# Distance matrix with tokens on partitions, context norms by TensorE, and a skewed read of long rows

## The chip, the cores and the metric

One core of a Trainium2 chip runs the kernel. The metric is the device time of one execution in microseconds (us), lower is better; where several runs were made, their median is given.

## The reference, cut to what matters

For each of 8 samples a context of 77 rows is aligned to a sequence of 512 normalised tokens by dynamic time warping (DTW); the aligned context is added to x, and a quantised two-layer network follows.

```python
def _align_one(small, large):              # small: context (77, 512), large: layernorm(x) (512, 512)
    D = sqrt(maximum(aa + bb - 2.0 * ab, 0.0))   # aa, bb: row sums of squares, ab = small @ large.T
    R = _dtw_cost(D)                       # R[i,j] = D[i,j] + min(R[i-1,j], R[i,j-1], R[i-1,j-1])
    i_idx, j_idx, valid = _backtrack(R, T_small, T_large)
    contrib = small[i_idx] * valid[:, None]
    return zeros((T_large, d)).at[j_idx].add(contrib)

x = x + vmap(_align_one)(ctx_1024, _layernorm(x))
x = x + ffn(_layernorm(x), w1, b1, w2, b2) # uint8 activations, int8 weights, 512 -> 2048 -> 512
```

## The kernel before, in words

B = 8 samples, S = 512 tokens, T = 77 context rows, D = 512 features. Five engine programs are written out by hand and meet at semaphores; nothing reorders them.

**Prologue.** For each sample b the VectorE loop at L735 takes statistics of x (L743), runs the small steps of a reciprocal square root (L678 to L686, L724), normalises sample p = b - 1 into Y (`normalized`, L714), and prepares the squares of y (`half_square`, L732): -0.5*D*variance terms spread over 77 columns into `bbw`. TensorE (`turn`, L1093) transposes Y, ScalarE copies the transposes from PSUM to YT (L521), and TensorE (`distances`, L1096) forms -(distance squared)/2 with context rows on the 77 output partitions: for each of four k a matmul of ctxT (128x77, stationary) with 512 columns of YT (L1108), and before the last of them four matmuls of `bbw` with the identity (L1105) that add the squares of y. ScalarE (`costs`, L492) makes relu(-2*product + aa) with the context's norm as bias (L499), the root (L502), and its square (L504). GpSimd corrects the root by one Newton step (L455, L458, L460) with a reciprocal guess from VectorE (L773); for the last sample VectorE does the three operations itself (L778 to L780). The context's norms come from ScalarE (L528), one sample per turn of its loop. Eight of the sixteen row maxima of W1 (`w1_max`, L702) and more are spread over the same VectorE loop by a table at L762.

**Through DRAM.** The DTW runs on 128 partitions: 16 chunks of CW = 33 tokens for each sample, one context row at a time, chunk c one step behind chunk c-1 (SK = 92 steps). The costs reach this layout through `cost_dram`: first zeros are written to all of it (L338, L340, from COST, which GpSimd clears at L440); each sample's 77x528 costs are then written in pieces of 33 words (L362) and read back as 16 rows of 3036 words (L353). SyncE issues all DMAs in the order of its program: x, constants, context, half of W1 (L333), the zeros, more x, and in the loop at L356 the costs with x of sample 7 and the biases (L368, L369) after sample 0, and the other half of W1 (L371) after sample 1.

**DTW and walk.** VectorE waits for all reads (L802) and runs 92 steps of scan and compares (L806 to L816), then walks back (L874 to L888) with TensorE moving the state between chunks (L1165). In the walk's spare slots it takes the maxima of W2 (`w2_max`, L854); the first of these waits for the load of W2 (L379), which SyncE issues once ScalarE has rounded all of W1.

**Beside it on ScalarE.** After the costs of sample 7 ScalarE sums the context rows (L540), splits the context into three bf16 parts together with TensorE (L554, L1140), then scales, rounds and copies W1 (L560, L568, L581), while TensorE transposes (L1153).

**After it.** The gathered context is added (L1197, L942), and the two layers run (L1256, L1317).

Of the kernel before, what the change touches and what calls it, by code (L numbers as in the profile page):

```python
# [28 lines left out]
P = 128  # L29
B, S, D = 8, 512, 512  # L30
T = 77
# [18 lines left out]
PAD = C * CW  # L50
# [39 lines left out]
def build(nc, x, ctx_in, w1, b1, w2, b2, identity, walk_step, codes_in, ends_in, columns_in, rows_in, out):  # L90
    with ExitStack() as stack:
# [22 lines left out]
        aa = sb("aa", [P, B])  # L114
        tiny = sb("tiny", [P, 1])
# [19 lines left out]
        cost_dram = nc.dram_tensor("cost_dram", (B, C * (SK + 1) * CW), F32, kind="Internal").ap()  # L135
# [32 lines left out]
        dist = [z[:, 0:4 * PAD].rearrange("p (n s) -> p n s", n=4) for z in (R, M)]  # L168
        bbw = R[:, 4 * PAD:4 * PAD + 2 * Q * T].rearrange("p (n q i) -> p n q i", n=2, q=Q)
# [141 lines left out]

        @block.sync
        def _(sp):
# [26 lines left out]
            sp.dma_start(cost_dram[:, C * SK * CW:].rearrange("b (o n) -> (b o) n", o=1),  # L340
                         COST[0:B, 0:C * CW]).then_inc(cost_dram_zeroed, 16)
            load_x(5)
            load_x(6)
# [5 lines left out]
            sp.wait_ge(cost_dram_zeroed, 16 * (B + 1))  # L349

            def read_costs(b):
                sp.wait_ge(costs_written[b % 2], 16 * (b // 2 + 1))
                sp.dma_start(COST[C * b:C * b + C, :],  # L353
                             cost_dram[b, 0:C * SK * CW].rearrange("(c t) -> c t", c=C)).then_inc(costs_in, 16)

            for b in range(B):  # L356
                if b < B - 1:
                    sp.wait_ge(costs_ready, b + 1)
                else:
                    sp.wait_ge(last_costs_ready, 1)  # L360
                skewed = cost_dram[b].rearrange("(c z) -> c z", c=C)[:, 0:T * CW]
                sp.dma_start(skewed.rearrange("c (i j) -> i c j", j=CW),  # L362
                             dist[b % 2][0:T, 3, :].rearrange("i (c j) -> i c j",
                                                              j=CW)).then_inc(costs_written[b % 2], 16)
                if b == 0:
                    load_x(7)
                    with nc.allow_non_contiguous_dma(reason="2048 words, off the critical path"):
                        sp.dma_start(bcol[:, 0:NF], b1.rearrange("(n p) -> p n", p=P)).then_inc(biases_in, 16)  # L368
                        sp.dma_start(bcol[:, NF:NF + K], b2.rearrange("(n p) -> p n", p=P)).then_inc(biases_in, 16)  # L369
                if b == 1:  # L370
                    sp.dma_start(RAW[:, 8:16, :], w1_v[:, 8:16, :]).then_inc(weights_in[1], 16)  # L371
# [4 lines left out]
            sp.dma_start(mean_dram.rearrange("j n p -> n j p"), mean_rows).then_inc(x_means_out, 16)  # L376
            sp.wait_ge(x_means_out, 16)
# [60 lines left out]
        def _(pool):  # L438
            g = nc.gpsimd
            g.memset(COST, 0.0).then_inc(cost_zeroed, 1)  # L440
# [4 lines left out]
            for n in range(2):  # L445
                g.memset(dist[n][0:T, 3, S:PAD], BIG).then_inc(setup_done, 1)
# [4 lines left out]
            for b in range(B - 1):  # L451
                t = dist[b % 2][0:T]
                pool.wait_ge(root_squared, b + 1)

                g.tensor_tensor(t[:, 2, 0:S], t[:, 0, 0:S], t[:, 2, 0:S], ALU.subtract).then_inc(rest_ready, 1)  # L455
                pool.wait_ge(rest_ready, b + 1)
                pool.wait_ge(recip_ready, b + 1)
                g.tensor_tensor(t[:, 2, 0:S], t[:, 2, 0:S], t[:, 3, 0:S], ALU.mult).then_inc(correction_ready, 1)  # L458
                pool.wait_ge(correction_ready, b + 1)
                g.tensor_tensor(t[:, 3, 0:S], t[:, 1, 0:S], t[:, 2, 0:S], ALU.add).then_inc(costs_ready, 1)  # L460
# [23 lines left out]
        def _(act):  # L484
# [7 lines left out]
            def costs(b):  # L492

                t = dist[b % 2][0:T]
                act.wait_ge(context_norms, b + 1)
# [5 lines left out]
                act.wait_ge(squares_ready, b + 1)  # L501
                a.activation(t[:, 1, 0:S], t[:, 0, 0:S], ACT.Sqrt, bias=tiny[0:T, :]).then_inc(root_ready, 1)  # L502
                act.wait_ge(root_ready, b + 1)
                a.activation(t[:, 2, 0:S], t[:, 1, 0:S], ACT.Square).then_inc(root_squared, 1)  # L504
# [3 lines left out]
            def context_out(h):  # L508
                for k in range(K):
                    act.wait_ge(context_turned, h * K + k + 1)  # L510
                    a.activation(ctxT[:, k, 4 * T * h:4 * T * h + 4 * T], bank[k][:, 0:4 * T],
                                 ID).then_inc(context_copied, 1)

            context_out(0)
            act.wait_ge(setup_done, 7)
            for b in range(B):
# [9 lines left out]
                if b >= 2:  # L526
                    act.wait_ge(context_norms, b - 1)
                a.activation(ybuf[0:T, 1 + b % 2, :], ctx_rows[0:T, b, :], ACT.Square,  # L528
                             accum_out=aa[0:T, b:b + 1]).then_inc(context_norms, 1)
# [123 lines left out]
        def _(dve):  # L653
# [72 lines left out]
            def half_square(p):  # L726
# [3 lines left out]
                if p >= 2:  # L730
                    dve.wait_ge(products_ready, p - 1)
# [616 lines left out]
```

## Time and profile before

| | us |
|---|---|
| median of 3 runs (lowest to highest) | 504.22 (502.64 to 506.89) |
| profiled execution | 502.87 |
| its span in the trace | 501.1 |
| busy in the span: TensorE / VectorE / ScalarE / GpSimd | 396.1 / 411.9 / 309.6 / 115.9 |
| first DTW scan | 97.4 |
| first W2 maximum in the walk | 158.6 |

The span begins with the first instruction and ends with the last; the profiled execution's own time is 1.8 us longer than its span, and 1.35 us under the median of the runs. Times in the trace count from the span's start. A row of a timeline gives start, duration, engine, line, operation and how often it stands there, and in brackets how long the engine had been idle and what released it. The granted clock is TensorE's, as a share of 2.4 GHz.

### The profile page before, as it was taken

To read this page: it belongs to the slowest core of one execution; us is meant where nothing else is said; L and a number is where in the kernel's file an instruction comes from. 1 tells how busy PE (TensorE), PEld (TensorE's weight loads), DVE (VectorE), ACT (ScalarE), POOL (GpSimd) and SP (SyncE) were. 2 spreads that over 40 slices of the span, in tenths; PEclk is the share of its full clock that TensorE was granted. 3 is DMA by queue.
4 is the path that set the end of the run, shared out by engine and by line. 5 is a ranking of instruction groups with operands and counts; after the bars stand their busy time and mean duration, and the time that the engine had idled before them with its cause. 6 is when DMAs were issued, how large, how long until landed. Compare 5 with 4: busy or idle time off the path is not lost.

```text
span 501.1 us, 6398 instructions
## 1 busy us (share of the span) xinstructions
PE 396.1 (79%) x1897; PEld 190.7 (38%) x1921; DVE 411.9 (82%) x1322; ACT 309.6 (62%) x445; POOL 115.9 (23%) x101
## 2 busy tenths in 40 slices
PE   1988885794321344489979999999999998999996
PEld 1645453221110122153334444444444443444442
DVE  5899966499999999768858987767675899997993
ACT  2556548568960334467848888888897999735000
POOL 2045435000000000031029500000000097046960
PEclk9998987555555555579989999999999999999999
DMA  7989874300036000007746676500006955996724
GB/s 271 333 311 201 197 87 57 46 1 2 1 128 260 1 1 1 0 2 293 295 168 252 273 308 264 245 0 1 0 1 246 377 216 205 404 421 227 251 84 167
DMA packets 32731, 82.64 MB, mean 165 GB/s; under 512 B 14435, under 2 KB 14768, under 8 KB 25709
## 3 DMA queue, kind: packets, MB, share of 16 engines
q1 hardware_dynamic: 32704, 82.34, 47.4%
q8 instruction: 10, 0.16, 0.1%
q14 instruction: 17, 0.14, 0.1%
HBM read 45.25 MB, written 36.45 MB: 163 GB/s over the span
## 4 chain that ended last, share of the span: by engine, by line
PE 47%; DVE 27%; DMA 9%; SPq 7%; ACT 5%; issue 4%; POOL 1%; DVEq 0%; POOLq 0%
PE bank L1256 22%; PE bank L1317 16%; DMA cost_dram<-big 8%; DVE big L881 4%; DVE big L806 4%; ACT big L649 4%; PE bank L1197 3%; SPq L327 3%; DVE big L814 2%; DVE part L854 2%; DVE big L816 2%; SPq L338 2%; DVE xq_store L1035 2%; DVE big L809 2%; PE bank L1237 1%
## 5 line engine op out<-in xcount | busy, mean ns | idle before, releaser
L1256 PE MATMUL bank<-xq_store,w1q_store 128*128 (+1 forms) x502 | 113.0, 383 | 1.5 <-DVE xq_store L988 0.9
L640 ACT ACTIVATE big<-bank,aff 128x512 f32<-128x512 f32 x128 | 99.5, 778 | 20.2 <-PE bank L1256 8.5
L1317 PE MATMUL bank<-w2q_store,xq_store 128*128 128x512 bf16 x438 | 96.9, 379 | 2.5 <-DVE xq_store L1035 1.8
L1005 DVE TENSOR_REDUCE hmax<-big 128x1 f32<-128x2048 f32 x30 | 68.0, 2280 | 11.8 <-ACT big L640 11.7
L649 ACT ACTIVATE big<-big,magic,qsc 128x2048 f32<-128x2048 f32 (+2 forms) x38 | 65.5, 1812 | 14.9 <-DMA big<-h_dram 11.4
L1256 PEld LDWEIGHTS bank<-xq_store,w1q_store 128*128 128x128 bf16 x512 | 49.8, 99 | 59.1 <-issue 3.2
L1317 PEld LDWEIGHTS bank<-w2q_store,xq_store 128*128 128x128 bf16 x448 | 43.6, 98 | 55.3 <-DVE xq_store L1035 3.4
L1035 DVE TENSOR_SCALAR xq_store<-big 128x2048 bf16<-128x2048 f32 (+2 forms) x38 | 48.1, 1305 | 5.4 <-ACT big L649 5.4
L481 POOL TENSOR_TENSOR ctx_rows<-ctx_rows 128x512 f32<-128x512 f32 x12 | 20.0, 1694 | 133.1 <-DVE ctx_rows L1057 117.7
L1165 PE MATMUL bank<-way,walk 128*128 128x1 bf16 x91 | 17.0, 186 | 42.3 <-DVE big L881 42.2
L1153 PE MATMUL bank<-identb,ybuf 128*128 128x128 bf16 x128 | 24.4, 293 | 20.9 <-ACT ybuf L568 19.0
L481 POOL TENSOR_TENSOR w1q_store<-w1q_store,ctx_rows 128x512 f32<-128x512 f32 x20 | 37.1, 1889 | 11.4 <-DMA w1q_store<-x_dram 11.4
L466 POOL TENSOR_SCALAR big<-big,limits 77x512 f32<-77x512 f32 x7 | 5.8, 840 | 142.0 <-DVE big L915 142.0
L1093 PE MATMUL bank<-ident,w1q_store 128*128 128x128 f32 x128 | 24.6, 340 | 8.2 <-DVE w1q_store L714 6.7
L1108 PE MATMUL bank<-w2q_store,big 128*77 128x512 f32 x64 | 31.0, 608 | 0.0
L881 DVE SCALAR_TENSOR_TENSOR big<-codes,bank,big 128x68 f32<-128x68 f32 x91 | 26.5, 291 | 5.1 <-PE bank L1165 4.6
L1165 PEld LDWEIGHTS bank<-way,walk 128*128 128x128 bf16 x91 | 9.5, 104 | 54.7 <-DVE big L881 54.7
L521 ACT ACTIVATE w2q_store<-bank 128x512 f32<-128x512 f32 x32 | 17.8, 601 | 19.1 <-PE bank L1093 19.0
L473 POOL TENSOR_SCALAR big<-big,norm 128x512 f32<-128x512 f32 x28 | 22.6, 830 | 28.2 <-DVE aff L974 28.2
L806 DVE TENSOR_TENSOR_SCAN big<-big 128x33 f32<-128x33 f32 x92 | 26.3, 286 | 2.5 <-DMA big<-cost_dram 2.5
L743 DVE BATCH_NORM_STATS2 stats<-big 128x6 f32<-128x512 f32 x32 | 21.2, 681 | 7.3 <-DMA big<-in_x 7.2
L1063 DVE TENSOR_TENSOR ybuf<-bank,ctx_rows 128x512 f32<-128x512 f32 x32 | 21.7, 679 | 6.2 <-PE bank L1317 6.2
(175 smaller groups left out, 652.5 us busy)
## 6 DMA issues: line engine op xcount, KB each, us to landing
h_dram<-big SPq DMA_DIRECT2D x16, 1024.0 KB, 3.8
big<-h_dram SPq DMA_DIRECT2D x16, 1024.0 KB, 8.7
x_dram<-big SPq DMA_DIRECT2D x8, 1024.0 KB, 3.9
big<-in_x SPq DMA_DIRECT2D x7, 1024.0 KB, 12.0
w1q_store<-x_dram SPq DMA_DIRECT2D x5, 1024.0 KB, 6.2
xq_store<-in_L_ffn_w SPq DMA_DIRECT2D x2, 2048.0 KB, 16.6
xq_store<-in_L_ffn_w SPq DMA_DIRECT2D x1, 4096.0 KB, 13.4
out<-w1q_store SPq DMA_DIRECT2D x4, 1024.0 KB, 8.2
```

The source lines that it names most:

```text
L481: g.tensor_tensor(XB[i % 3][:, q, :], XB[i % 3][:, q, :], b2row, ALU.add).then_inc(x2_biased, 1)
L640: a.activation(H[n % 4][:, f, :], bank[f % 6][:, :], ACT.Relu, bias=aff[:, 1, f:f + 1], scale=aff[:, 0, f:f + 1]).then_inc(hidden_ready, 1)
L649: a.activation(H[i % 4][:, f:f + m, :], H[i % 4][:, f:f + m, :], ID, bias=magic[:, :], scale=qsc[:, 1, 1:2]).then_inc(hidden_scaled, 1)
L806: v.tensor_tensor_scan(row(t + 1, 1, CW), M[:, t * CW:t * CW + CW], COST[:, t * CW:t * CW + CW], row(t + 1, 0, 1), ALU.min, ALU.add).then_ ...
L881: v.scalar_tensor_tensor(out=junk, in0=both, scalar=at, in1=N3[:, t, :].unsqueeze(1).broadcast_to([P, 2, RW]), op0=ALU.is_equal, op1=ALU.m ...
L1005: v.tensor_reduce(hmax[:, n * 4 + g:n * 4 + g + 1], H[n % 4][:, 4 * g:4 * g + 4, :].rearrange("p f s -> p (f s)"), AX, ALU.max).then_inc(h ...
L1035: v.tensor_scalar(HQ[:, i % 2, f:f + m, :], H[i % 4][:, f:f + m, :], MAGIC, 255.0, ALU.subtract, ALU.min).then_inc(hidden_rounded, 1)
L1093: last = t.transpose(bank[k][:, q * P:q * P + P], Y[:, b % 2, q, k * P:k * P + P], ident[:, :])
L1108: last = t.matmul(d, ctxT[:, k, b * T:b * T + T], YT[:, b % 2, k, :], start=(k == 0), stop=(k == K - 1))
L1165: t.matmul(bank[6][:, c - 1:c], walk[:, :], walked[:, c:c + 1], start=True, stop=True).then_inc(walk_stepped, 1)
L1256: last = t.matmul(bank[f % 6][:, :], W1[:, k, f * P:f * P + P], tokens(k), start=(k == 0), stop=(k == K - 1))
L1317: last = t.matmul(bank[4 * odd + q][:, :], HQ[:, odd, f, q * P:q * P + P], W2[:, f, :], start=(f == 0), stop=(f == NF - 1))
```

## The change

The product is turned round. Tokens lie on the 128 output partitions: for each k and each group q of 128 tokens the transposed y (128x128) is the stationary operand and 77 columns of the context move, into 4 x 77 = 308 columns of one bank. ctxT is stored times -2. The context's norms are added by one more matmul ahead of them, of the norm column spread over 128 columns with the identity repeated four times. The squares of y become ScalarE's bias, one column for each q, so relu is four instructions of 77 columns. All later operations on costs are 128x308 instead of 77x512. The last of them writes into `skew`, rows of 92 words whose last 15 are zeros; the sample's 512 rows go to DRAM in pieces of 92 words, and are read back as 16 rows of 3035 words, one less than 33 x 92, which gives the skew. COST now holds, per partition, 33 rows of 92, so the scan reads every 92nd word. The write of zeros shrinks to one DMA of 8 rows behind each sample's costs. x of samples 4 to 7 is loaded ahead of W1, W1's second half after sample 3, the biases after the means; the W1 maxima move to the loop's last turns. VectorE's guess waits for GpSimd's multiply of two samples earlier instead of for the write to DRAM; GpSimd's last operation, and VectorE's in sample 7, waits for the write instead.

```diff
-        dist = [z[:, 0:4 * PAD].rearrange("p (n s) -> p n s", n=4) for z in (R, M)]
-        bbw = R[:, 4 * PAD:4 * PAD + 2 * Q * T].rearrange("p (n q i) -> p n q i", n=2, q=Q)
+        dist = [z[:, 0:4 * N4].rearrange("p (n s) -> p n s", n=4) for z in (R, M)]
+        skew = [z[:, 4 * N4:4 * N4 + Q * SK].rearrange("p (q t) -> p q t", q=Q) for z in (R, M)]
...
+        def by_tile(row):
+            return row.rearrange("p (q i) -> p q i", q=Q)
...
             load_x(3)
+            sp.wait_ge(cost_zeroed, 2)
+            sp.dma_start(cost_dram[:, S * SK:], COST[0:B, 0:C * SK]).then_inc(cost_dram_zeroed, 16)
+            for b in range(4, B):
+                load_x(b)
             sp.dma_start(RAW[:, 0:8, :], w1_v[:, 0:8, :]).then_inc(weights_in[0], 16)
-            load_x(4)
-
-            sp.wait_ge(cost_zeroed, 1)
-            for b in range(B):
-                sp.dma_start(cost_dram[b, 0:C * SK * CW].rearrange("(c t) -> c t", c=C),
-                             COST[C * b:C * b + C, :]).then_inc(cost_dram_zeroed, 16)
...
-            load_x(5)
-            load_x(6)
...
             def read_costs(b):
                 sp.wait_ge(costs_written[b % 2], 16 * (b // 2 + 1))
-                sp.dma_start(COST[C * b:C * b + C, :],
-                             cost_dram[b, 0:C * SK * CW].rearrange("(c t) -> c t", c=C)).then_inc(costs_in, 16)
+                n = CW * SK - 1
+                sp.dma_start(COST[C * b:C * b + C, 0:n], cost_dram[b, 0:C * n].rearrange("(c t) -> c t", c=C)).then_inc(costs_in, 16)
...
-                sp.dma_start(skewed.rearrange("c (i j) -> i c j", j=CW),
-                             dist[b % 2][0:T, 3, :].rearrange("i (c j) -> i c j",
-                                                              j=CW)).then_inc(costs_written[b % 2], 16)
-                if b == 0:
-                    load_x(7)
...
+                sp.dma_start(cost_dram[b, 0:S * SK].rearrange("(q p t) -> p q t", q=Q, t=SK),
+                             skew[b % 2]).then_inc(costs_written[b % 2], 16)
+                if b == 3:
                     sp.dma_start(RAW[:, 8:16, :], w1_v[:, 8:16, :]).then_inc(weights_in[1], 16)
...
+                if b >= 2:
+                    pool.wait_ge(costs_written[b % 2], 16 * (b // 2))
+                g.tensor_tensor(skew[b % 2][:, :, 0:T], by_tile(t[:, 1, :]), by_tile(t[:, 2, :]), ALU.add).then_inc(costs_ready, 1)
...
-            for n in range(12, NF):
+            for n in range(10, NF):
...
-                v.tensor_scalar(bbw[:, p % 2, :, :], m[:, 4, :].unsqueeze(2).broadcast_to([P, Q, T]), -0.5 * D,
-                                None, ALU.mult).then_inc(half_squares, 1)
+                v.tensor_scalar(bb[:, p, :], m[:, 4, :], float(D), None, ALU.mult).then_inc(half_squares, 1)
...
-                for n in {3: [0], 4: [1], 5: [2], 6: [3], 8: [4], 9: range(5, 12)}.get(b, []):
+                for n in {8: [0, 1], 9: range(2, 7), 10: range(7, 10)}.get(b, []):
...
                     if n >= 2:
-                        dve.wait_ge(costs_written[n % 2], 16 * (n // 2))
+                        dve.wait_ge(correction_ready, n - 1)
...
-                a.activation(t[:, 0, 0:S], bank[4 + b % 2][0:T, :], ACT.Relu, bias=aa[0:T, b:b + 1],
-                             scale=-2.0).then_inc(squares_ready, 1)
+                for q in range(Q):
+                    ins = a.activation(t[:, 0, q * T:q * T + T], bank[4 + b % 2][:, q * T:q * T + T], ACT.Relu,
+                                       bias=bb[:, b, q:q + 1])
+                    ins.then_inc(squares_ready, 1)
...
-                v.tensor_tensor_scan(row(t + 1, 1, CW), M[:, t * CW:t * CW + CW], COST[:, t * CW:t * CW + CW],
+                v.tensor_tensor_scan(row(t + 1, 1, CW), M[:, t * CW:t * CW + CW], costs_at[:, t, :],
...
+                pe.wait_ge(context_norms, b + 1)
+                t.matmul(by_tile(d), aa[0:T, b:b + 1].broadcast_to([T, P]),
+                         ident[0:T, 0:T].unsqueeze(1).broadcast_to([T, Q, T]), start=True, stop=False)
                 for k in range(K):
-                    if k == K - 1:
-                        pe.wait_ge(half_squares, b + 1)
-                        for q in range(Q):
-                            t.matmul(d[:, q * P:q * P + P], bbw[:, b % 2, q, :], ident[:, :], start=False, stop=False)
                     pe.wait_ge(y_copied, b * K + k + 1)
                     pe.wait_ge(context_copied, (b // 4) * K + k + 1)
-                    last = t.matmul(d, ctxT[:, k, b * T:b * T + T], YT[:, b % 2, k, :], start=(k == 0),
-                                    stop=(k == K - 1))
+                    for q in range(Q):
+                        last = t.matmul(d[:, q * T:q * T + T], YT[:, b % 2, k, q * P:q * P + P], ctxT[:, k, b * T:b * T + T],
+                                        start=False, stop=(k == K - 1 and q == Q - 1))
```

On TensorE the last sample's transposes, its products, and the first matmul of the means stand so before; `w1q_store` is Y, `w2q_store` is YT, `big` holds ctxT and `bbw`.

```order
L1093 MATMUL bank<-ident,w1q_store 128x128 x16
L1108 MATMUL bank<-w2q_store,big 77x512 x3
L1105 MATMUL bank<-ident,big 77x128 x4
L1108 MATMUL bank<-w2q_store,big 77x512
L1119 MATMUL bank<-ident,mv 32x128
```

And so now:

```order
L1098 MATMUL bank<-ident,w1q_store 128x128 x16
L1107 MATMUL bank<-ident,aa 128x308
L1113 MATMUL bank<-big,w2q_store 128x77 x16
L1124 MATMUL bank<-ident,mv 32x128
L1127 MATMUL bank<-wstore,identb 32x128 x2
```

Eight matmuls of 512 or 128 columns became one of 308 and sixteen of 77, each of these with a stationary operand of its own.

On VectorE, from the normalising of the last sample (Y is `w1q_store`, W1 is `xq_store`) to the last costs, before:

```order
L714 TENSOR_SCALAR w1q_store<-big,mv,small 128x512 x4
L717 TENSOR_TENSOR small<-small,mv 128x4
L702 TENSOR_REDUCE wsc<-xq_store 128x1
L732 TENSOR_SCALAR big<-small 128x308
L773 TENSOR_SCALAR big<-big 77x512
L702 TENSOR_REDUCE wsc<-xq_store 128x1 x7
L773 TENSOR_SCALAR big<-big 77x512 x2
L778 TENSOR_TENSOR big<-big 77x512
L779 TENSOR_TENSOR big<-big 77x512
L780 TENSOR_TENSOR big<-big 77x512
L702 TENSOR_REDUCE wsc<-xq_store 128x1 x4
```

And now:

```order
L720 TENSOR_SCALAR w1q_store<-big,mv,small 128x512 x4
L723 TENSOR_TENSOR small<-small,mv 128x4
L708 TENSOR_REDUCE wsc<-xq_store 128x1 x2
L736 TENSOR_SCALAR bb<-small 128x4
L776 TENSOR_SCALAR big<-big 128x308
L708 TENSOR_REDUCE wsc<-xq_store 128x1 x5
L776 TENSOR_SCALAR big<-big 128x308
L708 TENSOR_REDUCE wsc<-xq_store 128x1 x3
L776 TENSOR_SCALAR big<-big 128x308
L781 TENSOR_TENSOR big<-big 128x308
L782 TENSOR_TENSOR big<-big 128x308
L784 TENSOR_TENSOR big<-big 128x4x77
```

The maxima left the turns of samples 3 to 6 and stand between the last three guesses; six more follow the last row.

## Rows read from the trace of the kernel before

**Rows 1.** Chain that ended last, 0 to 100 us: start, duration, what.

```profile
86.91 7.01 DMA cost_dram<-big
93.93 3.44 DMA big<-cost_dram
```

**Rows 2.** VectorE's timeline in the prologue.

```profile
22.86 0.69 DVE L743 BATCH_NORM_STATS2 stats<-big 128x6 f32<-128x512 f32 x1 [0.36 <-DMA big<-in_x]
...
26.41 2.86 DVE L714 TENSOR_SCALAR w1q_store<-big,mv,small 128x512 f32<-128x512 f32 x4
...
56.30 0.42 DVE L773 TENSOR_SCALAR big<-big 77x512 int32<-77x512 int32 x1 [0.95 <-DMA cost_dram<-big]
...
67.75 0.42 DVE L773 TENSOR_SCALAR big<-big 77x512 int32<-77x512 int32 x1 [3.67 <-DMA cost_dram<-big]
...
71.00 1.19 DVE L724 TENSOR_TENSOR small<-small 128x4 f32<-128x4 f32 x1
72.11 1.91 DVE L714 TENSOR_SCALAR w1q_store<-big,mv,small 128x512 f32<-128x512 f32 x4
```

**Rows 3.** VectorE's groups by line, 0 to 110 us: busy us, mean ns, idle before.

```profile
L702 DVE TENSOR_REDUCE wsc<-xq_store 128x1 f32<-128x512 f32 x16 | 10.1, 670 | 0.0
...
L773 DVE TENSOR_SCALAR big<-big 77x512 int32<-77x512 int32 x8 | 3.5, 439 | 9.0 <-DMA cost_dram<-big 8.5 <-ACT big L502 0.3
...
L732 DVE TENSOR_SCALAR big<-small 128x308 f32<-128x308 f32 x8 | 2.5, 311 | 0.1
...
L717 DVE TENSOR_TENSOR small<-small,mv 128x4 f32<-128x4 f32 x8 | 1.2, 152 | 0.0
...
L780 DVE TENSOR_TENSOR big<-big 77x512 f32<-77x512 f32 x1 | 0.7, 687 | 0.0
```

**Rows 4.** GpSimd's groups by line, 0 to 110 us.

```profile
L455 POOL TENSOR_TENSOR big<-big 77x512 f32<-77x512 f32 x7 | 9.0, 1279 | 27.4 <-ACT big L504 27.4
```

**Rows 5.** TensorE's timeline in the prologue (each f32 matmul stands as two).

```profile
20.40 1.29 PE L1080 MATMUL bank<-ident,ctx_rows 77*128 77x77 f32 x16 [0.18 <-DMA ctx_rows<-in_ctx]
...
72.79 4.32 PE L1093 MATMUL bank<-ident,w1q_store 128*128 128x128 f32 x16 [1.62 <-DVE w1q_store L714]
76.89 2.84 PE L1108 MATMUL bank<-w2q_store,big 128*77 128x512 f32 x6
...
80.44 1.02 PE L1108 MATMUL bank<-w2q_store,big 128*77 128x512 f32 x2
```

**Rows 6.** Windows, TensorE: length, busy, granted clock, DMA share, GB/s.

```profile
72.79:77.10 4.31, 4.11 (x17) 0.60 0.39 56
76.89:81.40 4.51, 4.51 (x18) 0.98 0.55 74
```

**Rows 7.** Weight loads by line, 0 to 110 us.

```profile
L1093 PEld LDWEIGHTS bank<-ident,w1q_store 128*128 128x128 f32 x128 | 19.3, 175 | 16.1 <-issue 9.7 <-DVE w1q_store L714 6.4
```

**Rows 8.** ScalarE's timeline in the prologue.

```profile
20.93 1.39 ACT L511 ACTIVATE big<-bank 128x308 f32<-128x308 f32 x4 [4.28 <-PE bank L1080]
...
81.55 0.69 ACT L499 ACTIVATE big<-bank,aa 77x512 f32<-77x512 f32 x1 [1.22 <-PE bank L1108]
...
83.03 0.63 ACT L504 ACTIVATE big<-big 77x512 f32<-77x512 f32 x1
83.56 0.61 ACT L540 ACTIVATE ybuf<-ctx_rows 77x512 f32<-77x512 f32 x1
```

**Rows 9.** SyncE's timeline: W2 is issued.

```profile
144.67 0.39 SPq L379 DMA_DIRECT2D xq_store<-in_L_ffn_w  x1
```

**Rows 10.** DMA issues by line: times issued, KB each, us to landing.

```profile
xq_store<-in_L_ffn_w SPq DMA_DIRECT2D x1, 4096.0 KB, 13.4
```

**Rows 11.** VectorE's timeline: the first maximum of W2 in the walk.

```profile
158.61 0.41 DVE L854 TENSOR_REDUCE part<-xq_store 128x1 f32<-128x256 f32 x1
```

**Rows 12.** VectorE's scans by line, 97.4 to 156 us.

```profile
L806 DVE TENSOR_TENSOR_SCAN big<-big 128x33 f32<-128x33 f32 x92 | 26.3, 286 | 2.5 <-DMA big<-cost_dram 2.5
...
L840 DVE TENSOR_TENSOR_SCAN big<-big 128x204 f32<-128x204 f32 x1 | 0.6, 584 | 0.0
```

More of the change, by code:

```diff
@@ L49 @@
 LAST = S - 1 - (C - 1) * CW
-PAD = C * CW
+N4 = Q * T
 DIAG = 40.0
@@ L114, in build @@
         aa = sb("aa", [P, B])
+        bb = sb("bb", [P, B, Q])
         tiny = sb("tiny", [P, 1])
@@ L376, in _ @@
             sp.dma_start(mean_dram.rearrange("j n p -> n j p"), mean_rows).then_inc(x_means_out, 16)
+            with nc.allow_non_contiguous_dma(reason="2048 words, off the critical path"):
+                sp.dma_start(bcol[:, 0:NF], b1.rearrange("(n p) -> p n", p=P)).then_inc(biases_in, 16)
+                sp.dma_start(bcol[:, NF:NF + K], b2.rearrange("(n p) -> p n", p=P)).then_inc(biases_in, 16)
             sp.wait_ge(x_means_out, 16)
@@ L439, in _ @@
             g = nc.gpsimd
-            g.memset(COST, 0.0).then_inc(cost_zeroed, 1)
+            g.memset(COST[0:B, 0:C * SK], BIG).then_inc(cost_zeroed, 1)
+            g.memset(COST[:, CW * SK - 1:CW * SK], 0.0).then_inc(cost_zeroed, 1)
             g.memset(tiny[:, :], 1e-30).then_inc(setup_done, 1)
@@ L492, in costs @@
             def costs(b):
-                t = dist[b % 2][0:T]
-                act.wait_ge(context_norms, b + 1)
+                t = dist[b % 2]
+                act.wait_ge(half_squares, b + 1)
                 act.wait_ge(products_ready, b + 1)
@@ L498, in costs, with context_norm @@
                     act.wait_ge(costs_ready, b - 1)
-                a.activation(t[:, 0, 0:S], bank[4 + b % 2][0:T, :], ACT.Relu, bias=aa[0:T, b:b + 1],
-                             scale=-2.0).then_inc(squares_ready, 1)
-                act.wait_ge(squares_ready, b + 1)
-                a.activation(t[:, 1, 0:S], t[:, 0, 0:S], ACT.Sqrt, bias=tiny[0:T, :]).then_inc(root_ready, 1)
-                act.wait_ge(root_ready, b + 1)
-                a.activation(t[:, 2, 0:S], t[:, 1, 0:S], ACT.Square).then_inc(root_squared, 1)
+                for q in range(Q):
+                    ins = a.activation(t[:, 0, q * T:q * T + T], bank[4 + b % 2][:, q * T:q * T + T], ACT.Relu,
+                                       bias=bb[:, b, q:q + 1])
+                    ins.then_inc(squares_ready, 1)
+                act.wait_ge(squares_ready, Q * (b + 1))
+                a.activation(t[:, 1, :], t[:, 0, :], ACT.Sqrt, bias=tiny[:, :]).then_inc(root_ready, 1)
+                act.wait_ge(root_ready, b + 1)
+                a.activation(t[:, 2, :], t[:, 1, :], ACT.Square).then_inc(root_squared, 1)
+            def context_norm(b):
+                if b >= 2:
+                    act.wait_ge(context_norms, b - 1)
+                if b % 4 == 0:
+                    act.wait_ge(context_in[b // 4], 16)
+                a.activation(ybuf[0:T, 1 + b % 2, :], ctx_rows[0:T, b, :], ACT.Square,
+                             accum_out=aa[0:T, b:b + 1]).then_inc(context_norms, 1)
             root(0, 1)
@@ L524, in _ @@
                     context_out(1)
[L526 to L529, printed above, removed]
+                if b + 1 < B:
+                    context_norm(b + 1)
                 if b >= 1:
@@ L777, in _ @@
                     dve.wait_ge(recip_ready, B)
-                    link(v.tensor_tensor(t[:, 2, 0:S], t[:, 0, 0:S], t[:, 2, 0:S], ALU.subtract))
-                    link(v.tensor_tensor(t[:, 2, 0:S], t[:, 2, 0:S], t[:, 3, 0:S], ALU.mult))
-                    v.tensor_tensor(t[:, 3, 0:S], t[:, 1, 0:S], t[:, 2, 0:S], ALU.add).then_inc(last_costs_ready, 1)
-            for n in range(12, NF):
+                    link(v.tensor_tensor(t[:, 2, :], t[:, 0, :], t[:, 2, :], ALU.subtract))
+                    link(v.tensor_tensor(t[:, 2, :], t[:, 2, :], t[:, 3, :], ALU.mult))
+                    dve.wait_ge(costs_written[n % 2], 16 * (n // 2))
+                    v.tensor_tensor(skew[n % 2][:, :, 0:T], by_tile(t[:, 1, :]), by_tile(t[:, 2, :]), ALU.add).then_inc(last_costs_ready, 1)
+            for n in range(10, NF):
                 w1_max(n)
```

38 lines of the change are left out of this document (15 added, 23 removed).

## The prediction

> **What bounds the kernel now.** I read the chain that ended last first, then each engine's timeline over the first 100 us, then the stretch where the DTW hands over to the walk. Everything the change touches lies ahead of the first DTW scan at 97.4 us. The chain there ends in the write of the last sample's costs, 7.01 us, and its read, 3.44 [rows 1]. Ahead of these VectorE sets the pace: from the turn that begins at 22.86 to the normalising of sample 7 at 72.11 it is nearly always busy, apart from waits for cost writes of 0.95 and 3.67 [rows 2]. So the prologue is one chain (call it A): VectorE's turns, transposes, products, costs on ScalarE, correction, write, read, DTW.
>
> The reader should also see a second chain (B) that leaves A where ScalarE ends the costs of sample 7. That is at 83.66, 83.03 + 0.63 [rows 8]. From there ScalarE sums and splits the context and rounds W1 without a wait for anything of A, and then SyncE issues the load of W2 at 144.67. It lands 13.4 later, at 158.07. VectorE wants it in the walk at 158.61 [rows 9 to 11]. The slack of B is 0.54 us. From 83.66 to the issue are 61.0 us that the change doesn't touch. Whatever A gains behind the end of the last costs, B doesn't gain, and VectorE would wait for W2 in the walk, where it sets the end.
>
> So the gain is the smaller of two shifts: that of the DTW's start, and that of ScalarE's last costs plus 0.54.
>
> **The change part by part.** First VectorE up to the normalising of sample 7, now at 72.11.
> - The two waits for cost writes: guesses now wait for a GpSimd multiply a turn earlier. 0.95 + 3.67 = 4.6 [rows 2].
> - Four W1 maxima leave the turns of samples 3 to 6: 4 x 0.67 = 2.7 [rows 3]. The ten that move into the last turns fall where VectorE waits for ScalarE (priced below).
> - Squares of y: 5 x (0.31 - 0.15), a four-column operation in place of 308: 0.8 [rows 3].
> - Guesses of 308 columns for 512: 5 x (0.44 - 0.26) = 0.9 [rows 3].
> - VectorE's instructions stretch while GpSimd works: 14 between the first, 2.86 where 1.91 is usual, and the last, 1.19 where 0.16 is usual, 10.2 us in all [rows 2]. GpSimd's three operations per sample shrink from 1.28 to about 0.77 in proportion to columns [rows 4], so 40% of it goes: 4.1. The bounds are 0 and 10.2.
>
> The sum is 13.1, and sample 7 is normalised from 59.0. x of samples 4 to 7 comes earlier than before, with 2 MB of W1 behind it, so I cost its waits at nothing; if that cover were gone, the 0.36 of rows 2 shows the size.
>
> From there (T) to the end of the last costs it is 83.66 - 72.11 = 11.55 now. Transposes end at T + 5.0, at a granted clock of 0.60 [rows 5, 6]. The removed products ran from 76.89 to 81.46, 4.6 us, at a clock of 0.98. The new ones: the norm matmul is two passes of 308 columns at 0.47 x 308/512 = 0.28, so 0.57 [rows 5]. The sixteen products are 32 passes of 77 columns, each with its own 128x128 f32 weights. The nearest row is the turning of the context: 16 passes of 77 columns, each with weights of 128 columns, in 1.29, or 0.081 each [rows 5]. 32 x 0.081 = 2.6. Together 3.2. The bounds of a pass are 0.081 and 0.175 + 0.081 = 0.256, where each load stands bare before its matmul [rows 7]; I take the lower, as the row has the very shape. The pieces of work are at the full clock (2.4 GHz) there; at the half clock (1.2 GHz) they would be 3.2 longer, and the transposes just before ran at 0.60 [rows 6], so I add 1.0.
>
> A rule of the Trainium skill speaks against this part. "TensorE: Matmul & The Clock Gate", section "LDWEIGHTS (loading the stationary operand)", gives a weight load's time as its columns over 1.2 GHz, which for 128 columns is an estimate of 107 ns, more than a pass of 77 columns: by it the products would cost 3.4 instead of 2.6. The trace disagrees: the pairs of the context's turning take 81 ns with their loads.
>
> ScalarE: relu becomes four instructions of 77 columns. Four copies of 308 columns take 1.39, 0.35 each [rows 8]; with a quarter of the columns I take 0.2 each, 0.8, bounds 0.4 and 1.4. Root and square go from 0.72 and 0.63 to about 0.55 and 0.46. With gaps 1.9, against 2.1. So T + 5.0 + 3.2 + 1.0 + 0.1 + 1.9 = T + 11.2: the last costs end at 70.2, a shift of 13.5. B's shift is 13.5 + 0.5 = 14.0.
>
> Chain A goes on: three corrections of 0.69 shrink to 0.49 each, 1.5 with gaps, so the write is issued at 71.8. The maxima between the guesses (two, five and three of 0.67) fit: the five end at T + 7.2 and the three at T + 9.5, ahead of the last root at about T + 10.7. The six after them lie beside write and read. The write: 512 pieces of 368 bytes for 1232 of 132. If time went with pieces it would be 2.9; the row has 7.01 [rows 1]. I take 4.5, bounds 2.9 and 7.0. The read keeps its 3.44. The DTW then starts at 79.7, a shift of 17.7.
>
> The DTW's scans read every 92nd word. No row shows a strided read. Below, it costs nothing. Above, a scan costs (584 - 286)/(204 - 33) = 1.74 ns per element [rows 12], and if the strided operand doubled that, 33 x 1.74 x 92 = 5.3 us. The nearest row is the scan itself; I take nothing, and note that A has 3.7 to spare before it counts.
>
> GpSimd's new wait for the write of two samples earlier holds up only its own last operation, behind which its next subtraction is queued; SyncE and ScalarE wait for it. The write was issued two turns ago, 12 us or more, so I cost it at nothing. The biases' DMAs go behind the means on SyncE, where it waits for W1's rounding anyway: nothing.
>
> **The sum.** A comes 17.7 earlier, B 14.0. VectorE waits some 3.7 us for W2 at its first maximum of the walk, and all behind it moves by 14.0. Against the profiled execution's 502.87 that is 488.9. The runs' median lies 1.35 above that execution; I put the forecast for a median half of that higher, 489.5.
>
> **The rivals.**
> - *W2 is not what is late*: it lands earlier than I read, or the context's split runs faster, and the time follows A. For it: a slack read as 0.54 hangs on one landing time. Against: nothing in B's 61 us is touched. 502.9 - 17.7 = 485.2.
> - *The strided scan*: it takes up to 5.3 more and A's shift falls to 12.4: 490.5; if the write also keeps its 7.0, to 9.9: 493.0. For it: every cost is in another part of the row. Against: the scan's 1.74 ns an element leaves room for a read. The Trainium skill has such a rule: "SBUF — State Buffer", section "Door 1: The DMA port swizzle", says that accesses which cross into a new 16-byte line pay a penalty. No row here shows whether VectorE's scan does.
> - *TensorE stays at the lower clock* through the prologue, since it has less to do per turn and waits more: at 0.60, as in the last transposes, a sample costs it some 7.8 us, and A and B shift by only 6 or so: 496.9. Against it: with more work the clock rose to 0.98 within the same sample [rows 6].
> - *Slower: weight loads stand bare.* A pass then costs 0.256, a sample 2.3 + 0.57 + 8.2 = 11.0 on TensorE, eight of them from 12.4 us on with the second context block reach 101.7, and the last costs end at 103.6, 19.9 later than now: 522.8. TensorE's present pace is 8.6 us a sample (12.4 to 81.46), so this decides from about 0.16 us a pass. For it: 175 ns mean for a load [rows 7]. Against it: 0.081 for load and matmul together [rows 5].
>
> **How the numbers follow.** Forecast 0.56, W2 not late 0.15, strided scan 0.15, lower clock 0.10, bare loads 0.04. The forecast's own bounds come mostly from the stretching by GpSimd (0 to 10.2 where I took 4.1) and from the clock. The range from 484 to 496.5 takes in the first three cases and nearly the fourth. Differences under 1%, 5 us, are about what can't be told from no change: faster by over 1% means below 499.2. Faster 0.91, within 1% 0.05, slower 0.04.
>
> **What would show it.** In the changed profile: VectorE's turns of samples 3 to 6 at about 7 us; sample 7 normalised near 59; 32 passes in 2.6 us; the last costs over near 70; the last write about 4.5; the first scan near 80; scans of 286 ns; W2 issued 61.0 us after the last costs; and a wait of VectorE for it at the first W2 maximum, about 3.7 us. I am wrong if there is no such wait, if the scans are longer by more than 40 ns each, or if TensorE, not VectorE, is what the turns wait for.

## The result, and the profile after

The changed kernel takes 488.81 us (median of 4 runs, 487.89 to 489.70) against 504.10 for the one before: a ratio of 0.969, 95% interval 0.966 to 0.972. Two further measurements beside the kernel before gave 0.976 (0.972 to 0.980) and 0.975 (0.972 to 0.978). The gain is 2.4 to 3.1%, or 15.3, 12.1 and 13.3 us. The forecast was 489.5, a gain of 14.7 against the 504.22 it started from.

| us from the span's start | before | after | shift | forecast shift |
|---|---|---|---|---|
| sample 7 is normalised from | 72.11 | 58.70 | 13.4 | 13.1 |
| last costs end on ScalarE | 83.66 | 69.82 | 13.8 | 13.5 |
| first DTW scan | 97.40 | 78.30 | 19.1 | 17.7 |
| W2 issued | 144.67 | 130.82 | 13.9 | 13.5 |
| first W2 maximum in the walk | 158.61 | 144.13 | 14.5 | 14.0 |
| span | 501.1 | 486.1 | 15.0 | 14.0 |

All times in the table are of one profiled execution of each kernel. The 0.5 us by which the span gains more than the first W2 maximum come behind that maximum, and were not traced further.

VectorE's waits up to 145 us, longest first, show in one view what was gained and what took its place (line, what it waited for, us in all, times, longest):

```profile
DVE stats L746 <- DMA big<-in_x: 6.7, 5, 4.1
DVE part L859 <- DMA xq_store<-in_L_ffn_w: 4.5, 1, 4.5
...
DVE big L776 <- ACT big L501: 1.9, 2, 1.3
```

The guesses (L776, L773 before) no longer wait for a cost write; the two such waits of [rows 2] are gone. The first W2 maximum (L859) now waits 4.5 us, where it found W2 there before [rows 11]. The timeline shows the place, in the fourth slot of the walk; W2's issue is SyncE's row:

```profile
144.13 0.42 DVE L859 TENSOR_REDUCE part<-xq_store 128x1 f32<-128x256 f32 x1 [4.54 <-DMA xq_store<-in_L_ffn_w]
```

```profile
xq_store<-in_L_ffn_w SPq DMA_DIRECT2D x1, 4096.0 KB, 13.3
```

130.82 + 13.3 is the 144.13 of the first maximum. From the last costs to the issue it is 61.0 us, as before.

VectorE's timeline in the turn of sample 5, and the last normalising, beside [rows 2]:

```profile
36.86 0.75 DVE L686 TENSOR_TENSOR small<-small 128x4 f32<-128x4 f32 x1
...
39.74 2.43 DVE L720 TENSOR_SCALAR w1q_store<-big,mv,small 128x512 f32<-128x512 f32 x4
...
58.70 1.91 DVE L720 TENSOR_SCALAR w1q_store<-big,mv,small 128x512 f32<-128x512 f32 x4
```

A turn is 7.0 us. Two instructions in it are still stretched while GpSimd works, 0.75 for 0.15 and 2.43 for 1.91, but less than the 2.86 and 1.19 of [rows 2]; 0.15 and 1.91 are the lengths of the same operations with GpSimd idle.

TensorE's timeline for samples 6 and 7, beside [rows 5], and its granted clock over that stretch (window, length, busy, clock, DMA share, GB/s), beside [rows 6]:

```profile
55.75 2.10 PE L1098 MATMUL bank<-ident,w1q_store 128*128 128x128 f32 x14 [0.62 <-DVE w1q_store L720]
57.68 0.68 PE L1107 MATMUL bank<-ident,aa 77*128 77x308 f32 x2
58.20 3.69 PE L1113 MATMUL bank<-big,w2q_store 128*128 128x77 f32 x32
61.73 1.91 PE L1098 MATMUL bank<-ident,w1q_store 128*128 128x128 f32 x16
63.48 0.68 PE L1107 MATMUL bank<-ident,aa 77*128 77x308 f32 x2
64.00 3.69 PE L1113 MATMUL bank<-big,w2q_store 128*128 128x77 f32 x32
```

```profile
50.00:67.70 17.70, 16.95 (x143) 1.00 0.68 185
```

A sample's products take from 58.20 to the next start at 61.73: 3.53 for 32 passes, 0.110 each. The transposes of sample 7 begin at 61.73 with no idle time ahead of them, though the whole of Y for sample 7 was there at 60.6. For the last sample TensorE is late, not VectorE; for sample 6 it waited 0.62 us for VectorE. (An f32 matmul stands as two passes in these rows, a transpose as one.)

The eight writes of the costs (184 KB each) and the scans:

```profile
DMA to landing us min/median/max: 2.8/3.3/10.5
```

```profile
L811 DVE TENSOR_TENSOR_SCAN big<-big 128x33 f32<-128x33 f32 x92 | 26.3, 286 | 2.1 <-DMA big<-cost_dram 2.1
```

A write of 512 pieces of 368 bytes lands in 3.3 us (median). The last one is issued at 71.39 and the read behind it at 74.44, some 3.0 later, where the last of 1232 pieces of 132 bytes took 7.01 [rows 1]. The 10.5 is sample 0's, issued at 30.98 while x and W1 are still loading. The scan with a strided operand takes 286 ns, to the nanosecond what it took with a contiguous one [rows 12].

### The profile page after: what moved, and what is told of

Read it like the earlier page. It is cut to its first block, busy times and chain, and to the rows that moved or that the text cites. A ratio compares the mean times of both kernels' runs of the same rounds, so it can differ in the third digit from the quotient of the medians.

```text
span 486.1 us, 6710 instructions
## 1 busy us (share of the span) xinstructions
PE 384.7 (79%) x2041; PEld 200.8 (41%) x2065; DVE 404.4 (83%) x1322; ACT 307.0 (63%) x469; POOL 107.5 (22%) x102
## 4 chain that ended last, share of the span: by engine, by line
PE 54%; DVE 20%; ACT 13%; DMA 6%; issue 4%; SPq 1%; POOL 1%; DVEq 0%; POOLq 0%; ACTq 0%
PE bank L1261 22%; PE bank L1322 16%; DVE big L886 4%; PE bank L1145 4%; ACT big L655 4%; PE bank L1202 3%; DMA big<-in_x 3%; DMA xq_store<-in_L_ffn_w 3%; DVE w1q_store L720 2%; DVE stats L746 2%; ACT xq_store L566 2%; DVE part L859 2%; DVE xq_store L1040 2%; PE bank L1242 2%; ACT w1q_store L587 1%
## 5 line engine op out<-in xcount | busy, mean ns | idle before, releaser
L1261 PE MATMUL bank<-xq_store,w1q_store 128*128 (+1 forms) x502 | 111.4, 379 | 1.5 <-DVE xq_store L993 0.9
L655 ACT ACTIVATE big<-big,magic,qsc 128x2048 f32<-128x2048 f32 (+2 forms) x38 | 65.6, 1811 | 14.0 <-DMA big<-h_dram 10.5
L1170 PE MATMUL bank<-way,walk 128*128 128x1 bf16 x91 | 17.0, 186 | 41.6 <-DVE big L886 41.5
L1113 PEld LDWEIGHTS bank<-big,w2q_store 128*128 128x128 f32 x256 | 29.8, 192 | 1.1
L1113 PE MATMUL bank<-big,w2q_store 128*128 128x77 f32 x256 | 29.5, 274 | 0.0
L587 ACT ACTIVATE w2q_store<-bank 128x512 bf16<-128x512 bf16 x16 | 9.2, 598 | 24.6 <-PE bank L1158 24.6
## 6 DMA issues: line engine op xcount, KB each, us to landing
xq_store<-in_L_ffn_w SPq DMA_DIRECT2D x1, 4096.0 KB, 13.3
```

What stands on the lines that cost most here:

```text
L655: a.activation(H[i % 4][:, f:f + m, :], H[i % 4][:, f:f + m, :], ID, bias=magic[:, :], scale=qsc[:, 1, 1:2]).then_inc(hidden_scaled, 1)
L1113: last = t.matmul(d[:, q * T:q * T + T], YT[:, b % 2, k, q * P:q * P + P], ctxT[:, k, b * T:b * T + T], start=False, stop=(k == K - 1 and ...
L1170: t.matmul(bank[6][:, c - 1:c], walk[:, :], walked[:, c:c + 1], start=True, stop=True).then_inc(walk_stepped, 1)
L1261: last = t.matmul(bank[f % 6][:, :], W1[:, k, f * P:f * P + P], tokens(k), start=(k == 0), stop=(k == K - 1))
```

## The experiments

The variants ran in three groups. Within a group all share a chip and the runs of the kernel before (medians 501.37, 502.03 and 502.04); across groups only ratios are compared. One and the same code also starts its turns sooner or later from one profiled execution to the next (VectorE's turn of sample 3 at 20.7 to 23.0), so places in the traces are compared from a common point.

### Is W2 what is late?

The load of W2 in four parts, each as soon as ScalarE has rounded the W1 tiles that it overwrites:

```diff
-            sp.wait_ge(weights_rounded, NF)
-            sp.dma_start(RAW.rearrange("p (n h) s -> p n h s", n=4), w2_v).then_inc(weights_in[2], 16)
+            for n in range(4):
+                sp.wait_ge(weights_rounded, 4 * n + 4)
+                sp.dma_start(RAW[:, 4 * n:4 * n + 4, :], w2_v[:, n, :, :]).then_inc(w2_in[n], 16)
...
-                if j == 0:
-                    dve.wait_ge(weights_in[2], 16)
+                if i == 0:
+                    dve.wait_ge(w2_in[n], 16)
```

> The changed kernel with the load of W2 in four parts, each issued as soon as ScalarE has rounded the four W1 tiles it overwrites, and each waited for by itself. Theory (W2 is what is late after the change: VectorE waits 4.5 us for it at the first maximum of the walk): that wait goes to nothing and the time falls by about 4.5 us, to some 484.3. Rival (something else of equal lateness stands right behind, or the wait is not on the path): 0 to 1 us. Scans, first scan at 78.3 and the last costs unchanged in both.

Measured: 483.61, 0.967 of before (0.960 to 0.974). Since the changed kernel had not run on that chip, both were measured side by side once more:

> The load of W2 in four early parts once more, now beside the changed kernel on one chip. Theory: 4.5 to 5 us faster than the changed kernel, or about 0.96 of before. Rival: within 1 us of it.

> The changed kernel unaltered once more, beside the split of W2 on one chip. Every theory: about 0.97 of before.

Measured: 484.32, 0.964 (0.961 to 0.968), against 488.76 for the changed kernel, 0.975 (0.972 to 0.978). The split gains 4.4 us, and the wait is gone. SyncE's timeline has W2's four issues begin at 110.02 in place of 130.53, and VectorE takes the first maximum at its own pace, 61.2 us after the first scan, as in the kernel before:

```profile
110.02 21.15 SPq L375 DMA_DIRECT2D xq_store<-in_L_ffn_w  x4
```

```profile
139.38 0.42 DVE L861 TENSOR_REDUCE part<-xq_store 128x1 f32<-128x256 f32 x1
```

This version is faster than both kernels.

The same edit in the kernel before:

> The kernel before with the load of W2 in four early parts. Theory (there W2 landed 0.54 us ahead of its use): within 0.5 us of before. Rival (W2's load costs bandwidth or queue time anyway, or was late already): 1 us or more either way.

Measured: 501.32 beside 501.37, a ratio of 1.000 (0.996 to 1.003). The edit that is worth 4.4 us after the change is worth nothing ahead of it, to within 1.8 us. So the wait is the change's own. The size of the slack, 0.54 us, is finer than this comparison can tell.

### Has the DTW's start time to spare?

```diff
             read_costs(B - 1)
+            sp.wait_ge(costs_in, 16 * B)
+            read_costs(B - 1)
...
-            dve.wait_ge(costs_in, 16 * B)
+            dve.wait_ge(costs_in, 16 * B + 16)
```

> The changed kernel with the last sample's costs read a second time after all reads, which the DTW waits for: the DTW starts some 3.5 us later (78.3 to about 81.8). Theory (the DTW's start has 4.5 us to spare behind W2): the time stays within 0.5 us, and the wait for W2 shrinks from 4.5 to about 1.0. Rival (the DTW's start sets the end): 3.5 us slower.

Measured: 487.80, 0.975 (0.968 to 0.981). VectorE's wait for W2 is what gave way, 0.5 for the 4.5 of the changed kernel:

```profile
DVE part L861 <- DMA xq_store<-in_L_ffn_w: 0.5, 1, 0.5
```

From the normalising of sample 7 to the first W2 maximum it is 84.8 us in this trace and 85.4 to 85.9 in three of the changed kernel (85.4, 85.9, 85.5), although the DTW starts 23.0 after that normalising in place of 19.6. A delay of 3.4 us at the DTW's start cost nothing.

> Both edits: W2 in four early parts, and the last costs read twice. Theory: with W2 out of the way the second read counts in full, so this is about 3.5 us slower than the split alone and about 1 us faster than the changed kernel. Rival (the DTW's start never counts): the same as the split alone.

Measured: 486.43, 0.972 (0.965 to 0.979), 2.8 slower than the split alone on the same chip; from the normalising of sample 7 to the first maximum it is 84.2 against 81.0, 3.2 more. With W2 out of the way the same second read counts almost in full.

### Where did the 4.6 us of waits for cost writes go?

```diff
                     if n >= 2:
-                        dve.wait_ge(correction_ready, n - 1)
+                        dve.wait_ge(costs_written[n % 2], 16 * (n // 2))
```

> The changed kernel with VectorE's guess waiting again for the write to DRAM of two samples earlier, as before. Theory A (the 4.6 us came from moving the wait): 3 to 5 us slower. Theory B (they came from writes that are issued sooner and land in 3.3 us; the wait is met before it is asked): within 0.5 us of the changed kernel, and no wait of VectorE for a cost write.

> The changed kernel unaltered, beside its variants on one chip. Every theory: about 0.969 of before.

Measured: 487.77 with the old wait, 489.96 without it, 0.971 (0.966 to 0.975) against 0.976 (0.972 to 0.980). VectorE has no wait for a cost write, and its turns from the first statistics of sample 3 to the normalising of sample 7 take 36.5 us in both: theory A is out, and the mechanism is theory B's. Its "within 0.5 us" is not met, though. The old wait is 2.2 us faster, and the four runs of each don't overlap (487.15 to 488.71 against 489.63 to 490.99). In the profiled executions 0.95 of it lies ahead of the turn of sample 3, two turns before the edited wait is first asked; where the rest comes from is open. The moved wait gains nothing.

### The order alone, in the kernel before

x of samples 4 to 7 ahead of W1, W1's second half after sample 3, the biases after the means, the new table of W1 maxima; the 77x512 costs, their 132-byte pieces and the nine writes of zeros stay:

```diff
-                if b == 0:
-                    load_x(7)
...
-                if b == 1:
+                if b == 3:
...
-                for n in {3: [0], 4: [1], 5: [2], 6: [3], 8: [4], 9: range(5, 12)}.get(b, []):
+                for n in {8: [0, 1], 9: range(2, 7), 10: range(7, 10)}.get(b, []):
```

> The kernel before with only the order changed: x of samples 4 to 7 ahead of W1 (behind the nine writes of zeros), W1's second half after sample 3, the biases after the means, W1 maxima in the loop's last turns. Theory: the maxima give 2.7 and the unblocked SyncE most of the 4.6 us of waits, so 4 to 7 us faster than before. Rival (the slow writes of 132-byte pieces are the waits' cause, whatever the order): 2 to 3 us faster.

Measured: 498.96, 0.994 (0.991 to 0.996), 3.1 faster: the rival's size. Up to the last normalising, VectorE still waits 4.3 us for cost writes, nearly the 0.95 + 3.67 of [rows 2]:

```profile
DVE big L769 <- DMA cost_dram<-big: 4.3, 1, 4.3
```

But it is not the same wait, and the size agrees by chance. Before, the 3.67 was for sample 2's write. It is issued at 52.05, behind W1's second half (50.50), and the chain of work that ended last shows how long it took (start, duration):

```profile
52.05 15.61 DMA cost_dram<-big
```

With W1's second half after sample 3, neither wait of [rows 2] is left. The new one is the guess of sample 2, asked at 45.65 and begun at 49.94, for sample 0's write (start, duration):

```profile
37.16 12.69 DMA cost_dram<-big
```

Sample 0's costs were there at 31.9, but SyncE, in the order of its program, was still issuing: the nine writes of zeros from 8.12, then four loads of x, W1's first half and the constants, without a gap until 37.04. In the changed kernel the same write is issued at 30.98, 0.4 after its costs are there. It lands at 41.5, and the guess of sample 2 begins at 42.36: in time by 0.9. An estimate from these rows: 12.69 from 31.9 on would end at 44.6, also ahead of the 45.65.

So the order did remove both waits, and by itself brought another, because SyncE came late to the first write. The changed kernel escapes that one by issuing the write in time. What of this is due to the single write of zeros, what to the larger pieces, and what to the smaller operations ahead of the write was not tried one by one. That larger and fewer pieces make a short write is seen at the last one, with no load of x or W1 beside it: 7.01 before, 5.37 with the order alone, 3.0 after the change. The order also cost VectorE 2.2 us of waiting for x of sample 4, which here stands behind the nine writes.

### Are the W1 maxima worth 2.7 us?

```diff
-                for n in {8: [0, 1], 9: range(2, 7), 10: range(7, 10)}.get(b, []):
+                for n in {5: [0], 6: [1], 7: [2, 3], 8: [4], 9: range(5, 10)}.get(b, []):
```

> The changed kernel with four of the W1 maxima back in the turns of samples 5 to 7, ahead of the last normalising (one, one, two), and the rest moved up. Theory (VectorE's turns set the pace, so each maximum costs its 0.6 to 0.67): sample 7 is normalised 2.4 to 2.7 later, and the whole is as much slower. Rival (TensorE, which is late for sample 7 after its products of sample 6, sets the pace): under 1 us slower.

Measured: 489.14 beside 489.96, 0.975 (0.970 to 0.980) against 0.976: no difference that these runs could tell, with some 2 us either way. The traces tell more. From the first statistics of sample 3 the last normalising comes after 38.7 us, 2.2 more than the 36.5 of the changed kernel: VectorE pays nearly 0.6 for each maximum, not far from the theory's 2.4 to 2.7 for the four. The last costs end after 48.8, only 1.2 more than its 47.6. The two maxima ahead of the normalising of sample 6 account for that (32.7 for 31.5). The two behind it cost VectorE 1.0 and the last costs nothing: these end 16.13 us after the normalising of sample 6, and 16.10 to 16.11 after it in the eight profiled executions of the changed kernel and of its variants described so far. There the rival is right. The transposes of sample 7 begin when TensorE is done with the products of sample 6, in this variant too:

```profile
58.14 3.69 PE L1113 MATMUL bank<-big,w2q_store 128*128 128x77 f32 x32
61.67 1.91 PE L1098 MATMUL bank<-ident,w1q_store 128*128 128x128 f32 x16
```

### Is it GpSimd that stretches VectorE's instructions?

```diff
-                g.tensor_tensor(t[:, 2, :], t[:, 0, :], t[:, 2, :], ALU.subtract).then_inc(rest_ready, 1)
+                g.tensor_tensor(t[:, 2, 0:1], t[:, 0, 0:1], t[:, 2, 0:1], ALU.subtract).then_inc(rest_ready, 1)
...
-                g.tensor_tensor(t[:, 2, :], t[:, 2, :], t[:, 3, :], ALU.mult).then_inc(correction_ready, 1)
+                g.tensor_tensor(t[:, 2, 0:1], t[:, 2, 0:1], t[:, 3, 0:1], ALU.mult).then_inc(correction_ready, 1)
```

> The changed kernel with GpSimd's subtract and multiply cut to one column; left out is the correction of the root for samples 0 to 6. Theory A (GpSimd's work stretches VectorE's instructions, 6.1 us in all ahead of the last normalising, two thirds of it from these two): sample 7 is normalised about 4 us earlier, and the whole is 3 to 4 us faster. Theory B (TensorE's products of sample 6 and 7 set the end of the costs by now, VectorE's turns only their start): VectorE gains 4, of which the last costs get all but what TensorE's own 6 us a sample takes back: 2 to 3 us. Rival (the stretch has another cause): VectorE's instructions stay as long, under 0.5 us.

Measured: 484.41 beside 488.76, 0.965 (0.961 to 0.968) against 0.975: 4.35 faster. The last normalising starts at 53.99 for 58.44, the last costs end at 65.57 for 69.55. The normalising of sample 6, with nothing large on GpSimd at that time, against the 2.43 above:

```profile
49.98 1.91 DVE L720 TENSOR_SCALAR w1q_store<-big,mv,small 128x512 f32<-128x512 f32 x4
```

So the stretch comes from GpSimd's two-operand work. How, the ends show. This operation of GpSimd in the changed kernel stands beside VectorE's 0.75 us at 36.86:

```profile
36.75 0.84 POOL L457 TENSOR_TENSOR big<-big 128x308 f32<-128x308 f32 x1
```

It ends at 37.59, VectorE's at 37.61. The same holds for all six lengthened four-column operations of the changed kernel and all twelve of the kernel before between sample 3's turn and the last normalising: each ends 0.01 to 0.04 us after an operation of GpSimd. What a small operation loses is the rest of the one that GpSimd is in.

Of the gain, 4.0 of VectorE's 4.45 us reach the last costs. The whole follows those through W2 (the wait for it is still there, 5.1), not through the DTW's start.

### Why did a pass take 0.110 and not 0.081?

```diff
-                        last = t.matmul(d[:, q * T:q * T + T], YT[:, b % 2, k, q * P:q * P + P], ctxT[:, k, b * T:b * T + T],
+                        last = t.matmul(d[:, q * T:q * T + T], YT[0:T, b % 2, k, q * P:q * P + P], ctxT[0:T, k, b * T:b * T + T],
```

> The changed kernel with the products' contraction cut to 77 of each 128 rows; left out are 51 features of every 128, so the path and output differ. It asks why a pass took 0.110 us and not the 0.081 of the context's turning. Theory A (a weight load of fewer rows is shorter): passes of 0.07 to 0.08, the last costs 1.0 to 2.5 us earlier. Theory B (rows don't matter; a real f32 matmul's weight load takes longer than a transpose's): passes stay at 0.110 and the time within 0.5 us.

Measured: 489.35 beside 488.76, 0.975 (0.971 to 0.979). The pass didn't move. This row stands at the full clock, and 44.70 to the next start at 48.23 is again 3.53 for 32:

```profile
44.70 3.69 PE L1113 MATMUL bank<-big,w2q_store 77*128 77x77 f32 x32
```

The number of rows is not the cause. Counted in the same way, from start to start, the context's turning takes 1.12 us for 16 passes (20.40 to 21.52, [rows 5]), 0.070 each. That transposes as such load faster, theory B's second half, fits but was not tried by itself: what tells the products' passes from the context's turning at the same shape stays open.

In the profiled execution of this variant TensorE was busy from 21.97 to 48.6, then idle for 0.6, and from about 49 us the granted clock was 0.50, the half clock (1.2 GHz); for the last sample's products, from 75.86, it was back at 0.96. (Two shorter stretches at 0.53, from 21.97 to 25.0 and from 34.97 to 36.7, came before.) So its places behind 48 us are not compared with other runs, but they show what the half clock costs. The same 32 passes, from their start to that of the next transposes:

```profile
53.50 6.95 PE L1113 MATMUL bank<-big,w2q_store 77*128 77x77 f32 x32
60.24 3.62 PE L1098 MATMUL bank<-ident,w1q_store 128*128 128x128 f32 x16
```

6.74 us in place of 3.53, with TensorE busy without a break. This execution took 501.36 us, the other four of the variant 487.52 to 490.48: the lower clock, had it come every time, would have been dearer than the 496.9 of its rival.

## Why the prediction was right, and where it wasn't

**Two chains, and the smaller shift.** Right, and shown: the forecast of a new wait of 3.7 us for W2 came as 4.5 (5.1 and 4.9 in two more profiled executions); splitting W2 took it away and gave 4.4 us; the same split gave nothing before the change; a second read hid behind it. The 61.0 us between the last costs and W2's issue, and W2's 13.3 to 13.4, did not change.

**VectorE up to sample 7, 13.1.** Measured 13.4, of which 0.6 is that the turn of sample 3 began at 22.23 for 22.86. The waits (4.6) went. Of the stretch by GpSimd 6.1 us is left, worked out as before from the lengthened rows, where 10.2 - 4.1 = 6.1 was forecast; its cause is shown. The *maxima at 4 x 0.67 = 2.7* were about right: put back, the four cost VectorE 2.2. They stood in the turns of samples 3 to 6, ahead of the normalising of sample 6, where such a cost reaches the last costs in full. In part the close agreement is luck, since the kernel before varies from one execution to the next. With only W2 split (which changes nothing in the prologue) its waits were 2.8 and not 4.6, and the stretch from the first statistics of sample 3 to the last normalising took 47.5 us, not the 49.3 of the execution that I read.

**From there to the last costs, 11.2.** Measured 11.12, and that it fits is luck: two errors met. *"Passes of 0.081"* is the step that failed: they took 0.110, and the products with the norm's matmul 3.53 + 0.52 = 4.05 in place of 3.2. The row that I held to be of "the very shape" was of transposes, and by its starts it was 0.070 a pass. The rule of the Trainium skill that I had set aside ("TensorE: Matmul & The Clock Gate", section "LDWEIGHTS (loading the stationary operand)") gives an estimate of 107 ns for a load of 128 columns, from columns over 1.2 GHz. By that number the trace agrees, within 3 ns; that the weight load is what sets the pace was not shown. The 1.0 added for the clock made up for it, and was not needed: from 12 us to the last products the clock was granted in full in this execution. In others it was not always (0.62 from 48 to 52 us in the variant with the maxima put back). ScalarE's four relus took 0.97, not 0.8.

**What is late for the last sample** I had as VectorE; it is TensorE, which needs 5.8 us a sample and gets two samples 5.0 us apart (53.71 and 58.70), since the last turn has no statistics. My T + 5.0 for the end of the transposes came true (63.64 for 58.70 + 5.0) for another reason than the one given: it is the queue behind sample 6, not the clock. For sample 6, whose transposes wait for VectorE, it is T + 4.1 (55.75 + 2.10 for 53.71). I had named it as a sign of being wrong if the turns waited for TensorE. They don't, up to sample 6; only the last sample does.

**The write, 4.5 between 2.9 and 7.0.** 3.0 for the last, near the 2.9 that time in proportion to pieces would give. With the last costs 0.4 sooner and the read 0.4 longer than forecast it accounts for the 1.4 by which the DTW came earlier than forecast, and that only lengthened the wait for W2.

**The strided scan, nothing.** 286 ns before and after. By the Trainium skill's rule on 16-byte lines ("SBUF — State Buffer", section "Door 1: The DMA port swizzle") it would have been dearer. The measurement decides: this scan of 33 f32 words at a step of 368 bytes shows no price at all.

**The moved wait at nothing, and why.** I had booked the 4.6 to "guesses now wait for a GpSimd multiply". The sum was right, the reason wasn't: with the old wait back nothing is lost. The order of the DMAs removed both waits, and a first write issued in time kept a third from taking their place; how that splits into zeros, pieces and smaller operations is open.

The rivals with bare weight loads (0.256 a pass, slower) and with the lower clock fell with the rows above; that W2 is not late fell with the split.

## What to carry to other kernels

When a change shortens a long stage, look for every chain that leaves that stage ahead of its end: the gain is that of the chain which gains least, and what is behind it turns into a wait at a place that looks unrelated. A load that waits for the last of many tiles to be free is such a chain, and splitting it by tiles costs nothing; here, measured side by side, it made a change worth 2.5% into one worth 3.6%. A gain that is booked to a moved wait should be tested by moving the wait back, since what it waited for may no longer be late. And when a variant shows a wait of the old size, look at which transfer it is for before calling it the old one.

## What the runs showed of the hardware that I had not expected

- An f32 pass of 77 columns with its own 128-column weights takes 0.110 us at the full clock, with 128 rows or with 77, while sixteen transposing passes with weights of 128 columns and 77 columns to move take 1.29 in all, 0.070 from start to start [rows 5].
- While GpSimd works on two operands, some of VectorE's instructions are held until that operation ends and others are left alone. A four-column tensor-tensor takes 0.75 for 0.15 and ends within 0.04 us of GpSimd's operation; the normalising takes 2.43 for 1.91; statistics and row maxima keep their length (five maxima beside GpSimd's work take 0.61 us each, six with it idle 0.61). From the first statistics of sample 3 to the normalising of sample 7 the same instructions took 36.0 to 36.6 us in nine profiled executions.
- The time to landing of a write depends on what was issued ahead of it: 1232 pieces of 132 bytes took 5.4 to 7.0 us as the last write, and 15.6 when issued 1.5 us behind a load of 2 MB.
- Strided reads of f32 by the scan cost nothing (286 ns either way).
